# First attention of a two-layer network: 32 equal rounds in place of seven ticks a pair of heads

**Trace summary.** The page is one execution under the profiler, slowest core; times in us unless marked ns, Lnnn a source line. Parts: engine busy times, 40 slices in busy tenths (PEclk is TensorE's granted clock), DMA queues, the critical chain, the costliest instruction groups (busy, mean ns, idle before and its releaser), DMA issues.

```text
span 474.1 us, 10189 instructions; the slowest of 8 cores (466.5 to 474.1 us)
## 1 busy us (share of the span) xinstructions
PE 352.7 (74%) x3833; PEld 287.8 (61%) x3833; DVE 319.2 (67%) x778; ACT 278.9 (59%) x410; POOL 222.2 (47%) x139
## 2 busy tenths in 40 slices
PE   3776868768687778868675599617699998949594
PEld 2554657647576557657564598506476666748593
DVE  1555877947979487777968278895566777747452
ACT  2277758738687576867772044443677667627332
POOL 2133495655976658696776500100436656740000
PEclk9868979899898898979877589755989999967888
DMA  5365489698797969989998820106347869970000
GB/s 140 122 88 91 69 155 203 81 218 152 147 212 104 219 142 204 198 164 172 177 222 149 150 72 1 46 0 240 71 112 143 147 138 162 165 141 1 1 1 11
DMA packets 214880, 59.61 MB, mean 126 GB/s; under 512 B 204208, under 2 KB 213296, under 8 KB 214832
## 3 DMA queue, kind: packets, MB, share of 16 engines
q1 hardware_dynamic: 214832, 58.96, 63.9%
HBM read 8.48 MB, written 0.13 MB: 18 GB/s over the span
## 4 chain that ended last, share of the span: by engine, by line
PE 37%; DVE 24%; ACT 17%; issue 14%; DMA 6%; POOL 3%; DVEq 0%; SPq 0%; POOLq 0%; ACTq 0%
PE big L859 7%; DVE p_big L1185 5%; PE small L859 4%; PE av L866 4%; ACT hl_two L1058 3%; ACT probs L1059 3%; PE av L868 3%; PE av L867 3%; ACT v_all L960 3%; DVE probs L1200 3%; POOL hl_big L652 2%; DMA pT_big<-hl_big 2%; ACT p_big L1048 2%; DVE hl_big L1318 2%; PE big L690 2%
## 5 line engine op out<-in xcount | busy, mean ns | idle before, releaser
L652 POOL TENSOR_TENSOR hl_big<-p_big,hl_big 128x1024 f16<-128x1024 f32 (+3 forms) x64 | 113.5, 1791 | 60.7 <-ACT p_big L1048 51.5
L1185 DVE CUSTOM_DVE_ANT_0 p_big<-big,mask 128x1024 f32<-128x1024 f32 (+3 forms) x64 | 63.0, 1021 | 31.4 <-PE big L859 30.9
L664 POOL TENSOR_TENSOR hl_two<-probs,hl_two 128x1024 f16<-128x1024 f32 (+1 forms) x32 | 52.8, 1652 | 63.5 <-ACT probs L1059 32.1
L1046 ACT ACTIVATE hl_big<-p_big,neg_max 128x1024 f16<-128x1024 f32 (+2 forms) x48 | 49.6, 1034 | 26.6 <-DMA pT_big<-hl_big 19.3
L1048 ACT ACTIVATE p_big<-p_big,neg_max 128x1024 f32<-128x1024 f32 (+3 forms) x64 | 61.9, 979 | 0.2
L866 PE MATMUL av<-v_all,pT_big 128*128 128x65 f16 x416 | 48.7, 204 | 15.1 <-DMA pT_big<-hl_big 7.5
L652 POOL TENSOR_TENSOR hl_small<-p_small,hl_small 128x1280 f16<-128x1280 f32 x16 | 45.4, 2857 | 22.8 <-DVE hl_small L1318 13.1
L866 PEld LDWEIGHTS av<-v_all,pT_big 128*128 128x128 f16 x416 | 41.0, 103 | 24.4 <-DVE o_first L1216 9.1
L867 PE MATMUL av<-v_all,pT_big 128*128 128x64 f16 x416 | 48.6, 204 | 0.0
L868 PE MATMUL av<-v_all,pT_big 128*128 128x65 f16 x416 | 48.5, 203 | 0.0
L868 PEld LDWEIGHTS av<-v_all,pT_big 128*128 128x128 f16 x416 | 41.9, 106 | 0.0
(11 more groups left out here) (389 smaller groups left out, 1121.5 us busy)
## 6 DMA issues: line engine op xcount, KB each, us to landing
h_nat<-in_L_ffn_h_w SPq DMA_DIRECT2D x2, 1024.0 KB, 9.6
pT_big<-hl_big SPq DMA_TRANSPOSE x64, 4.1
w_qk<-in_L_attn_Wqkv_w SPq DMA_DIRECT2D x2, 512.0 KB, 4.3
w_nat<-in_L_ffn_w_w SPq DMA_DIRECT2D x3, 256.0 KB, 6.9
x_tok<-in_x SPq DMA_DIRECT2D x1, 512.0 KB, 5.8
w_qk<-in_L_attn_wq SPq DMA_DIRECT2D x8, 64.0 KB, 2.7
w_qk<-in_L_attn_wk SPq DMA_DIRECT2D x8, 64.0 KB, 3.5
w_vo<-in_L_attn_wv SPq DMA_DIRECT2D x1, 512.0 KB, 6.2
```

Source lines behind the costliest of these rows:

```text
L652: nc.gpsimd.tensor_tensor(hl_of(k, e)[:, width:2 * width], p_of(k, e)[:, 0:width], hl_of(k, e)[:, 0:width], ALU.subtract).then_inc(lo_pool, 1)
L664: nc.gpsimd.tensor_tensor(part_of(h, m, 1), probs[:, h % 2, SLOT_KEYS[m]], part_of(h, m, 0), ALU.subtract).then_inc(pl_done, 1)
L1046: nc.scalar.activation(hl_of(k, e)[:, 0:keys], probabilities, ACT.Exp, scale=-1.0, bias=bias).then_inc(hi_act, 1)
L1185: nc.vector.tensor_tensor_reduce(out=p_of(k, e)[:, to:to + keys], in0=(big if m >= 4 else small)[e][:, at:at + keys], in1=mask[:, S - keys ...
```

**Timings so far.**

| | us |
|---|---|
| Time, median of 3 | 476.63 (476.36 to 477.85) |
| The profiled execution's own time | 475.93 |
| Its span, slowest core (cores: 466.5 to 474.1) | 474.1 |
| PE busy | 352.7 (74%) |
| DVE busy | 319.2 (67%) |
| ACT busy | 278.9 (59%) |
| POOL busy | 222.2 (47%) |
| Chain that ended last: PE, DVE, ACT, issue, DMA, POOL | 37%, 24%, 17%, 14%, 6%, 3% |

**Task.**

```python
def _L0_attn_ref(x, wq, wk, wv, wo):          # x (2, 1024, 128), 16 heads of 64
    q, k, v = (proj(wq), proj(wk), proj(wv))
    scores = jnp.einsum('bhqd,bhkd->bhqk', q, k) * scale
    scores = jnp.where(causal, scores, -jnp.inf)
    probs = jax.nn.softmax(scores, axis=-1)
    out = jnp.einsum('bhqk,bhkd->bhqd', probs, v)
    return jnp.einsum('bse,he->bsh', out, wo)
...
x = _layernorm(x + _L0_attn_ref(...))          # the first attention
x = _layernorm(x + _L0_ffn_ref(...))           # int8 matmul, per-token scale
x = _layernorm(x + _L1_attn_ref(...))          # second attention, ghost in the sum
x = _layernorm(x + _L1_ffn_ref(...))           # gated feed-forward with ternary weights
```

**Patch.** The pair's ticks become four rounds. Round s takes tile 7 - s (BIG) and tile s (LITTLE) of both heads: nine key blocks a head in every round. Both tiles of a head share a buffer of 9 x 128 columns, the big tile from its start and the little one at its end, one DMA transpose of 18 blocks, and the four outputs of a round share one PSUM bank and one normalisation; two banks take turns. Values follow three rounds behind the scores. The high part of every big tile, tile 4 too, is now a second exponential on ACT. The high part of the little tiles is a reduction over one element (a maximum, float32 to float16) on DVE, in place of a cast. There are 2 buffers a head for the float32 rows and 3 for the parts and the turned parts. z_tok and pT_two move into the region that these rows use. Lines that go from functions printed above are left out below.

```diff
-TICKS = ((7,), (0, 1), (6,), (2,), (5,), (3,), (4,))
-
-JOBS = ((7,), (6,), (5,), (0, 1, 2, 3), (4,))
-SMALL = 3
-JOB_TICK = (0, 2, 4, 5, 6)
-VALUE_TICK = (4, 6, 8, 9, 10)
-ON_ACT = 3
-
-FIRST_JOBS, FIRST_NEGS, FIRST_GROUPS = 10 * PAIRS, 16 * PAIRS, 4 * PAIRS
-FIRST_SCORES = 2 * len(TICKS) * PAIRS
+ROUNDS = 4 * PAIRS
+LAG = 3
+BIG, LITTLE = 0, 1
+WIDTH = 9 * P
+
+FIRST_JOBS, FIRST_NEGS, FIRST_GROUPS, FIRST_SCORES = 2 * ROUNDS, 4 * ROUNDS, ROUNDS, 4 * ROUNDS
...
+def tile_of(n, size):
+
+    return 7 - n % 4 if size == BIG else n % 4
+
+
+def columns_of(n, size):
+
+    keys = (tile_of(n, size) + 1) * P
+    return slice(0, keys) if size == BIG else slice(WIDTH - keys, WIDTH)
+
+
+def count_of(n, size, e):
+
+    return 4 * n + 2 * size + e + 1
...
+    for n in range(ROUNDS + LAG):
+        p, i = divmod(n, 4)
+        m = n - LAG
+        if n >= ROUNDS:
+            if n == ROUNDS:
+                steps.append(("hi", n - 1))
+            steps += [("av", m, e) for e in range(2)] + [("norm1h", m)]
+            continue
+        if p + 1 < PAIRS:
+            new = list(pair_items(p + 1, HEAD_RING))
+            items = {0: new[:1], 1: new[1:3], 2: new[3:], 3: late[2 * p:2 * p + 2]}[i]
+        else:
+            items = {1: [("item", "wo", (0, 0), "AD", HEAD_RING)], 2: [("item", "wo", (0, 1), "AD", HEAD_RING)]}.get(i, [])
+        values = [[("av", m, e)] if m >= 0 else [] for e in range(2)]
+        steps += [("s1", n, BIG)] + items + values[0]
+        steps += [("neg1", n, BIG, 0)] + [("rest",) + s[1:] for s in items] + [("neg1", n, BIG, 1)]
+        steps += [("hi", n - 1)] if n else []
+        steps += [("s1", n, LITTLE)] + values[1] + [("exp1", n, BIG)]
+        steps += [("neg1", n, LITTLE, e) for e in range(2)] + [("exp1", n, LITTLE)]
+        if m >= 0:
+            steps.append(("norm1h", m))
         if n == 0:
             steps.append(("scale", 0))
...
+        steps += early[3 * n:3 * n + 3]
+        if n == 4:
             steps.append(("bv_top",))
...
     return steps + [("heads_end", 0)]
...
-        p_big = sb("p_big", [P, 4, 2 * BANK], F32, rows)
-        hl_big = sb("hl_big", [P, 4, 4 * BANK], F16, rows)
-        pT_big = sb("pT_big", [P, 4, 16, P], F16, rows)
+        p_job = sb("p_job", [P, 4, WIDTH], F32, rows)
+        hl_job = sb("hl_job", [P, 6, 2 * WIDTH], F16, rows)
+        pT_job = sb("pT_job", [P, 6, 18, P], F16, rows)
...
-        sb("rows_end", [P, 24 * 256])
-
-        rows = ExitStack()
-        p_small = sb("p_small", [P, 2, 10 * P], F32, rows)
-        hl_small = sb("hl_small", [P, 2, 20 * P], F16, rows)
-        pT_small = sb("pT_small", [P, 2, 20, P], F16, rows)
-        rows.close()
-        z_tok = sb("z_tok", [P, TB, P])
-        pT_two = sb("pT_two", [P, 3, 24, P], F16)
-        sb("small_end", [P, 8 * 256])
+        sb("rows_end", [P, 48 * 256])
...
+                elif step[0] == "hi":
+                    _, n = step
+                    for e in range(2):
+
+                        sp.wait_ge(lo_pool, count_of(n, LITTLE, e))
+                        if n >= 3:
+                            sp.wait_ge(av_done, 2 * (n - 3) + e + 1)
+                        sp.dma_start(pT_job[:, 3 * e + n % 3, :, :], hl_of(n, e), transpose=True).then_inc(turned_of(n, e), 16)
...
+                elif step[0] == "hi":
+                    n = step[1]
+                    for size in (BIG, LITTLE):
+                        for e in range(2):
+                            columns = columns_of(n, size)
+
+                            pool.wait_ge(exp_done, count_of(n, size, e))
+                            pool.wait_ge(hi_act if size == BIG else hi_dve, 2 * n + e + 1)
+                            nc.gpsimd.tensor_tensor(hl_of(n, e)[:, WIDTH + columns.start:WIDTH + columns.stop],
+                                                    p_of(n, e)[:, columns], hl_of(n, e)[:, columns],
+                                                    ALU.subtract).then_inc(lo_pool, 1)
...
+            def scores(n, size):
+
+                p, m = n // 4, tile_of(n, size)
+                side, keys = p % 2, (m + 1) * P
+                if n % 4 == 0 and size == BIG:
                     after("q", p, 1)
...
+                if n == 0 and size == BIG:
                     pe.wait_ge(consts, MASKS)
...
+                for e in range(2):
+                    if n:
+
+                        pe.wait_ge(neg_done, count_of(n - 1, size, e))
+                    free(*((2 * e, 2 * e + 1) if size == BIG else (4 + e,)))
+                    if size == LITTLE:
+                        scored[e] = count_of(n, size, e)
+                for wq, wk, first, final in ((q_hi, k_lo, True, False), (q_lo, k_hi, False, False), (q_hi, k_hi, False, True)):
                     for lo in range(0, keys, BANK):
                         cols = max(min(BANK, keys - lo), 2 * P)
...
+                        for e in range(2):
+                            r = slice(e * D, (e + 1) * D)
+                            last = mm((big, small)[size][e][:, lo:lo + cols], wq[side][r, m * P:(m + 1) * P],
+                                      wk[side][r, lo:lo + cols], start=first, stop=final)
+                            if final and lo + BANK >= keys:
+                                last.then_inc(mx_done, 1)
 
...
+            def values(n, e):
+
+                h = 2 * (n // 4) + e
+                if n == 0 and e == 0:
                     after("v", 0, TB - 1, 0)
                     pe.wait_ge(consts, CONSTS)
...
+                if n < 2 and e == 0:
+                    free(6 + n % 2)
+                if n == 16 and e == 0:
                     after("v", 0, TB - 1, 1)
...
+                if n >= 2:
+
+                    pe.wait_ge(norm_done, n - 1)
+                pe.wait_ge(turned_of(n, e), 16 * (n // 3 + 1))
+                for size in (BIG, LITTLE):
+                    m = tile_of(n, size)
+                    at = (2 * (size == BIG) + e) * (D + 1)
                     for j in range(m + 1):
...
+                        k = columns_of(n, size).start // P + j
+                        last = weighted(av_ps[n % 2][:, at:at + D + 1], pT_job[:, 3 * e + n % 3, k, :],
+                                        pT_job[:, 3 * e + n % 3, 9 + k, :], v_all[:, h, j, :], j == 0, j == m)
                 last.then_inc(av_done, 1)
...
+                    _, n, size = step
+                    m, columns = tile_of(n, size), columns_of(n, size)
                     for e in range(2):
...
+                        place, bias = p_of(n, e)[:, columns], neg_max[:, e, m:m + 1]
+                        act.wait_ge(neg_done, count_of(n, size, e))
+                        if size == BIG:
+                            if n >= 3:
+
+                                act.wait_ge(turned_of(n, e), 16 * (n // 3))
+                            nc.scalar.activation(hl_of(n, e)[:, columns], place, ACT.Exp, scale=-1.0,
+                                                 bias=bias).then_inc(hi_act, 1)
+                        nc.scalar.activation(place, place, ACT.Exp, scale=-1.0, bias=bias).then_inc(exp_done, 1)
...
+            def negate(n, size, e):
+
+                m, columns = tile_of(n, size), columns_of(n, size)
+                keys = (m + 1) * P
+                if n == 0:
                     dve.wait_ge(consts, MASKS)
...
+                dve.wait_ge(mx_done, count_of(n, size, e))
+                if n >= 2:
+
+                    dve.wait_ge(lo_pool, count_of(n - 2, LITTLE, e))
+                nc.vector.tensor_tensor_reduce(out=p_of(n, e)[:, columns], in0=(big, small)[size][e][:, 0:keys],
+                                               in1=mask[:, S - keys:S], scale=-SCALE, scalar=-MASKED, op0=ALU.add,
+                                               op1=ALU.min, accum_out=neg_max[:, e, m:m + 1]).then_inc(neg_done, 1)
 
...
+            def normalise(n):
+
+                first, p = n % 4, n // 4
+                ps = av_ps[n % 2][:, 0:4 * (D + 1)]
+
+                dve.wait_ge(av_done, 2 * n + 2)
+                if n:
+
+                    dve.wait_ge(norm_done, n)
+                inv = l_inv[:, :].unsqueeze(2)
+                link(nc.vector.reciprocal(inv, ps.rearrange("p (g d) -> p g d", g=4)[:, :, D:D + 1]))
+                tt(o_first[:, first:8 - first:7 - 2 * first, 2 * p * D:(2 * p + 2) * D].rearrange("p t (e d) -> p t e d", e=2),
+                   ps.rearrange("p (t e d) -> p t e d", t=2, e=2)[:, :, :, 0:D],
+                   l_inv[:, :].rearrange("p (t e) -> p t e", t=2).unsqueeze(3).to_broadcast([P, 2, 2, D]),
                    ALU.mult).then_inc(norm_done, 1)
 
...
+                elif kind == "hi":
+                    n = step[1]
+                    columns = columns_of(n, LITTLE)
+                    for e in range(2):
+                        dve.wait_ge(exp_done, count_of(n, LITTLE, e))
+                        if n >= 3:
+                            dve.wait_ge(turned_of(n, e), 16 * (n // 3))
```

(129 more changed lines are left out.)

**Forecast.** The prediction took uneven work passed in program order to bound the first attention: a pair falls to 26.6 us, 1.7 x 8 = 13.6 us saved, plus about 2 at the end; 476.6 - 15.6 = 461 us, between 448 and 477.

**Outcome.** Run time went down by 5.5%.

The changed kernel took 451.15 us (median; 447.79 to 451.82) against 476.50 us of the kernel before; the ratio is 0.945, 95% interval 0.9413 to 0.9487. It is faster by 25.4 us, where the forecast was 15.6. The time lies inside the forecast range of 448 to 477 us.

What follows compares the result with a forecast made beforehand.

Steps and rivals of the forecast that it cites:

- Faster, by fewer waits: First attention: uneven work passed in program order bounds a pair; waits fall from 5.1 to 2.6 us; faster with 0.8.
- The floor: First attention: ACT's work per pair, as the busiest engine, rises from 22.3 to 24.0 us.
- Waits before: First attention, kernel before: 5.1 us of a 28.3 us pair are waits, DVE's own share being 23.2 us.
- The added and removed work: Per pair: DVE loses 4.7 us of casts, gains 3.4 of reductions, falls 1.3 to 21.9; ACT gains 1.7 of exponentials.
- Two output banks: Values in first attention: two banks by parity, where values waited for the normalisation, help shrink waits; no size of its own.
- Three rounds ahead of their use: First attention: transposes run three rounds before their use, helping shrink the waits; no size of its own.
- The two ends: Stage's first and last pairs: 1.7 us saved as in all eight; at the end, long transpose sooner, about 2 us.
- The other side: PE's strict order, shared score banks and 32 rounds of hand-overs: 7.3 us a round, 484 us; slower had chance 0.14.

**Why the prediction was right in direction and range, and too small by ten microseconds.**

**The main cause.** The gain is idle time between engines in the first attention, taken out by four equal rounds a pair of heads in place of seven uneven ticks, with the values three rounds behind the scores and three buffers a head for the high and low parts and for the turned parts. ACT, busiest in the new form, was idle 8.1 us of a 28.2 us pair before and 2.4 us of 23.9 after, while its work rose from 20.1 to 21.4 us. That the new order needs this depth is shown: the changed kernel with its values two rounds behind in place of three took 494.0 us, and with two buffers in place of three 483.8 us, both slower than the 475.6 us of the kernel before beside them. The other part, the order, is shown less fully. Depth added to the old order of seven ticks brought nothing: 475.0 us with a third buffer of high and low parts, and 508.6 us with values a tick later and a third buffer of turned parts; both buffers together with the later values were not run. An uneven pairing of the tiles (12, 10, 8, 6 key blocks in place of nine each) cost 10.9 us more, measured at the shallow depth only. Two further things in the change were not taken back by themselves: the move of tile 4's high part from a cast on DVE (1.53 us a head) to ACT, and the single transpose and normalisation of a round. And TensorE's mean granted clock rose from 0.90 to 0.99 over the six pairs, which no run parts from the rest.

**Faster, by fewer waits: right.** The prediction said that no engine was full and that the passing of uneven work in program order bound the pair. The busiest engine before, PE, had 22.2 of 28.2 us, and DVE 21.3.

**The floor: the step that failed.** The prediction took ACT, which would be the busiest engine, at 22.3 us a pair before and 24.0 after, scaled from one 30-us stretch, put 2.6 us of waits on it and came to 26.6 us. The waits left after the change were near (2.4 us). The floor was not: the six whole pairs show 20.1 and 21.4 us. The stretch of 30 us held more than its share of ACT's work, 23.61 us where the mean of the six pairs gives 120.78 x 30 / 169.27 = 21.4. With the right floor the same reasoning gives 20.1 + 1.7 + 2.6 = 24.4 us a pair, 3.8 us saved in each. That one term is most of the missing gain of a pair: 4.4 us were saved and 1.7 forecast.

**Waits before: too small.** The prediction gave 5.1 us a pair, on DVE from the same stretch; the six pairs show 6.9 us on DVE and 8.1 on ACT. It then halved them, with no row behind the half, and put that on ACT. That ACT's idle time came out at 2.4 us is luck as to the number, since it fell from 8.1 and not from 5.1.

**The added and removed work: nearly right.** DVE fell by 0.8 us a pair (forecast 1.3), ACT rose by 1.3 (forecast 1.7). Reductions in place of the little tiles' casts, though, earned nothing: with these casts put back alone the changed kernel took 447.4 us. Reductions put alone into the kernel before, in place of all its casts, made it 4.7 us slower; its 640-column job went from 1.53 to 0.81 us and its 1,280-column job from 0.82 to 1.48, and that the longer one is to blame is likely and not shown.

**Two output banks: named as a reason, and not one.** With one bank for all rounds the changed kernel took 447.9 us, and PE waited 1.5 us for the normalisation before its values. What the 16.0 us of such waits cost the kernel before was not measured there.

**Three rounds ahead of their use: right, and more than the prediction made of it.** It was one clause there. Without the third round or without the third buffer none of the gain is left.

**The two ends: too large.** The prediction counted 1.7 us for each of eight pairs and about 2 us at the end, because the last long transpose would start sooner. The second pair began 3.4 us later than before. From the last pair's first exponential to the last normalisation, forecast 1.7 + 2 us less, it is 1.5 us less. The last transpose on the chain started not sooner but later, 33.2 us behind that exponential (240.27 - 207.10) where it was 31.0 (260.86 - 229.86); what was saved is behind its start, 6.1 us to the last normalisation in place of 9.9. So two errors offset each other: the six pairs between saved 26.15 us where the forecast for six is 10.2, and the ends lost 1.9 where it has 5.4 saved.

**The other side.** The prediction's way to a slower kernel was 7.3 us a round, from the strict order of scores, items and values on PE. The rounds took 6.0 us at depth three, and 192.38 / 24 = 8.0 us with values two rounds behind: the danger was real, and the third round averts it. The wait that grew was another than the one named, PE's for the transposes, 40.6 us between 60 and 245 us.

The Trainium skill's page "Perfetto Trace Analysis", section "Optimization Strategy", says that a gap which keeps coming back on the engine that should be saturated can mean too few buffers. The changed kernel bears it out on ACT, its busiest engine (33.2 us of waits for a transpose with two buffers, 3.2 with three). In the kernel before, where ACT was not the busiest, a third buffer removed 19.3 us of such waits and no time. A wait tells that a buffer is late, not that the end would move.

**What to carry to other kernels.**

Take an engine's share from a stretch that is a whole number of periods, between two records of the same instruction; a round number of microseconds was 10% off here, and that was most of the error in a pair. Count the first and the last period apart from the rest; they did not gain what the middle ones did. When work is pipelined through a DMA transpose, lag and buffers belong together: take away either in a trial before you credit the order, since each alone gave back more than the gain. A wait that is long in the list is not yet a price; remove it alone and see whether the end moves.

**What the runs showed of the hardware that was not expected.**

The cast from float32 to float16 on DVE had no fixed price: 1.53 us in the mean for 640 columns and 0.82 for 1,280 in the kernel before, and in the changed kernel with casts 0.46 us for 128 columns but 0.29 for 256. The reduction had one. The jobs of the kernel before (shortest, median and longest in ns; 50 to 250 us), first as casts, then as reductions:

```profile
L1318 DVE CAST hl_small<-p_small x14: 816/822/826, 56.7 to 227.4; 128x1280 f16<-128x1280 f32 x14
L1318 DVE CAST hl_big<-p_big x14: 478/1110/2877, 62.0 to 233.6; 128x640 f16<-128x640 f32 x14
```

```profile
L1318 DVE TENSOR_REDUCE hl_small<-p_small x14: 1475/1476/1482, 56.4 to 230.1; 128x1280 f16<-128x1280 f32 x14
L1318 DVE TENSOR_REDUCE hl_big<-p_big x14: 807/810/812, 63.0 to 234.5; 128x640 f16<-128x640 f32 x14
```

In one pair two 640-column casts took 3.27 us from 121.86, while two subtractions ran on POOL from 118.73 to 124.38 us. The Trainium skill's page "SBUF — State Buffer", section "SBUF: two separate sides", says that DVE in a two-port mode and GpSimd lock a shared pair of ports, and that the one which comes second is held up whole; the durations agree, though no run here takes POOL's subtractions away to prove it. The longer casts cost no time in the changed kernel.

The DMA share did not mark a ceiling. It was 0.93 at 170 GB/s over the six pairs before and 1.18 at 198 GB/s after, a share above one. The page "Perfetto Trace Analysis" of the Trainium skill, section "Identifying the Most-Contended Engine", calls occupancy misleading for DMA with its 16 engines; the trace agrees.

The granted clock of TensorE rose from 0.90 to 0.99 of its 2.4 GHz level over the six pairs, as PE's idle time fell from 6.0 to 3.8 us a pair. PE's busy time fell from 22.2 to 20.1 us a pair, for the same work in the program, of which the traces hold 1,858 and 1,801 matmuls. With values two rounds behind, PE was idle 8.1 us a pair and the clock was 0.85. So a part of the gain may come from the clock; no run parts it from the rest.
